# Parity groups for the patch transposes, one region in a pass's last step, separate columns for the coarsest decays, relaid orders

## The edit

- `turn` and `tc` take the patches by the parity of their row and column, so that group k holds the patches that `up` step k reads; `up` steps 0 to 3 each wait for one copy. Groups 0 and 2 each wait for a part of the normalised image.
- The steps are reordered: the last of the nine touches region 1 only. `edge`, `fin` and the last store take region 0 after step 8 and region 1 after step 9.
- The decays of unit 0 get columns at the end of buffer hb[0]. For sample 0 they are computed by one VectorE product (`dl`) and one exponential. For the other samples 16 exponentials stay, which wait for a reduction of the sample before and no longer for its scans.
- For sample 0 the softplus table is loaded before `f1e`.
- The last store of the kernel is split in two, rows 0 to 10 and rows 11 to 27.
- The orders of all four engines' steps are relaid.

```diff
@@ -54,10 +54,11 @@
 REG_ROWS = [(0, 17), (11, 28)]
-UP_STEPS = ([[(a, b)] for a in (1, 2) for b in (1, 2)]
-            + [[(a, 1), (a, 2)] for a in (0, 3)] + [[(1, b), (2, b)] for b in (0, 3)]
-            + [[(0, 0), (0, 3), (3, 0), (3, 3)]])
+UP_STEPS = ([[(a, b)] for b in (1, 2) for a in (1, 2)]
+            + [[(0, 1), (0, 2)]] + [[(1, b), (2, b)] for b in (0, 3)]
+            + [[(0, 0), (0, 3), (3, 0), (3, 3)]] + [[(3, 1), (3, 2)]])
 N_UP = len(UP_STEPS)
+REG_STEPS = [N_UP - 1, N_UP]
 CLAMP = 256.0
 SLOPE = 0.2
 UP_GAIN = 2.0 ** 0.5
@@ -118,6 +119,13 @@
 }
+def tables_for(kind, s):
+    if (kind, s) == ("f1e", 0):
+        return [TABLE_SOFTPLUS]
+    return TABLES.get(kind, [TABLE_LOG, TABLE_SOFTPLUS, TABLE_SILU])
 NARROW = {("f2",): 0, ("f3",): 1, ("v", 0): 0, ("bc", 0): 1, ("v", 1): 0, ("bc", 1): 1,
           ("cen", 0): 0, ("var", 0): 1, ("cen", 1): 0, ("var", 1): 1}
@@ orders (SP, PE, ACT, DVE), all four relaid; of DVE's only the place of the new step is shown @@
...
+ms.1@1 mc.1@1 ms.0@3 mb.1@1 md.1@1 mc.0@3 mx.1@1 sp4.0@0 mb.0@3 mr.0.1@3 mr.1.1@3 sp4.1@0 dl@0 db.0@0 sc.0.0@0 hc.0@0
...
@@ -593,8 +602,8 @@
             if (p, s) in SEEDED:
                 v = NC * SEEDED.index((p, s)) + c
-                return [(layer_shared, v + 1)] if reg else [(layer_edges, 2 * v + 2)]
-            return [(layer_added, 3 * c + 3 - reg if p == FIRST else 3 * NC + 2 * c + reg + 1)]
+                return [(layer_shared, v + 1)] if reg else [(layer_edges, 2 * v + 1)]
+            return [(layer_added, 3 * c + 2 + reg if p == FIRST else 3 * NC + 2 * c + reg + 1)]
@@ -680,6 +689,10 @@
                     BANK[(kind, s, a, reg)] = len(bank_free[reg])
                     bank_free[reg].append(layer_left(a[0], s, a[1], reg))
+        def parity_group(k):
+            return [(i, j) for i in (k % 2, k % 2 + 2) for j in (k // 2, k // 2 + 2)]
@@ -761,6 +774,13 @@
         def seg(buf, lev):
             n = LEN[lev] + 1
             return buf[:, 0:(4, 16, 16)[lev] * n].rearrange("p (n l) -> p n l", l=n)
+        def decays(u):
+            if u == 0:
+                n = 16 * (LEN[2] + 1)
+                return hb[0][:, 2 * n:3 * n]
+            return da[:, :]
@@ -797,6 +817,14 @@
                 def store(s, c):
+                    if (s, c) == (X_KEPT, NC - 1):
+                        top = SHARED[0] * WW
+                        sp.wait_ge(*layer_left(LAST, s, c, 0)[0])
+                        sp.dma_start(chunk(t["out"], s, c)[:, 0:top], x_last(s)[:, c, 0:top]).then_inc(y_stored, 16)
+                        for done in layered(LAST, s, c):
+                            sp.wait_ge(*done)
+                        sp.dma_start(chunk(t["out"], s, c)[:, top:HW], x_last(s)[:, c, top:HW]).then_inc(y_stored, 16)
+                        return
                     for done in layered(LAST, s, c):
                         sp.wait_ge(*done)
                     sp.dma_start(chunk(t["out"], s, c), x_last(s)[:, c, :]).then_inc(y_stored, 16)
@@ -994,11 +1022,11 @@
                     gk = (LAST_GN, FIRST_GN)[p]
                     out = take_ring("turn", s, p, c, k)
-                    if k == 0:
-                        pe.wait_ge(gn_act[gk][c], normed(gk, s))
-                    for j in range(4):
-                        h0 = PATCH0[k]
-                        mm = nc.tensor.transpose(out[0:KP, j * P:(j + 1) * P],
+                    if k in (0, 2):
+                        pe.wait_ge(gn_act[gk][c], gn_at(gk, s, 6) + k // 2)
+                    for n, (i, j) in enumerate(parity_group(k)):
+                        h0 = PATCH0[i]
+                        mm = nc.tensor.transpose(out[0:KP, n * P:(n + 1) * P],
                                                  xp[:, c, j, h0 * TILE:(h0 + TILE) * TILE], ident[:, :])
                     mm.then_inc(turned, 1)
@@ -1012,8 +1040,8 @@
                 def up(s, p, c, u):
                     out = take_ring("up", s, p, c, u)
-                    if u == 0:
-                        pe.wait_ge(turn_copied, 4 * chunk_pass(p, s, c) + 4)
+                    if u < 4:
+                        pe.wait_ge(turn_copied, 4 * chunk_pass(p, s, c) + u + 1)
                     if PASS_SEQ.index((p, s)) == [q for q, _ in PASS_SEQ].index(p) and c == 0 and u == 0:
                         pe.wait_ge(s_kron, 16 * (3 - 2 * p))
@@ -1059,7 +1087,7 @@
                             mm = nc.tensor.matmul(img(ps[:, reg, 0:17 * WW])[:, h + h0:h + h1, w + w0:w + w1],
                                                   ys[0:KP, y % NY, at + n * P:at + (n + 1) * P],
                                                   down_k[1 - p][0:KP, 4 * a + b, h0:h1, w0:w1],
-                                                  start=fresh, stop=(u == N_UP - 1), skip_group_check=True)
+                                                  start=fresh, stop=(u == REG_STEPS[reg] - 1), skip_group_check=True)
                     mm.then_inc(down_sum, 1)
@@ -1363,8 +1391,8 @@
                     if i >= 2 and k == 0:
                         act.wait_ge(up_sum, N_UP * (i - 1))
-                    nc.scalar.copy(xt[0:KP, c, 4 * k:4 * k + 4, :],
-                                   ring("turn", s, p, c, k)[0:KP, :].rearrange("p (j n) -> p j n", n=P)).then_inc(turn_copied, 1)
+                    nc.scalar.copy(xt[0:KP, c, :, :].rearrange("p (i j) n -> p i j n", j=4)[:, k % 2::2, k // 2::2, :],
+                                   ring("turn", s, p, c, k)[0:KP, :].rearrange("p (i j n) -> p i j n", i=2, n=P)).then_inc(turn_copied, 1)
                 def lk(s, p, c, u):
@@ -1377,18 +1405,20 @@
                 def edge(s, p, c):
-                    act.wait_ge(down_sum, N_UP * (chunk_pass(p, s, c) + 1))
+                    i = chunk_pass(p, s, c)
                     image = (x_last(s) if p == LAST else x_of(s))[:, c, :]
                     r0, r1 = SHARED[0] * WW, SHARED[1] * WW
-                    if p == FIRST:
-                        nc.scalar.activation(image[:, r1:HW], ps[:, 1, r1 - r0:17 * WW], ACT.Identity, accum_out=gsum_b[:, 1, c:c + 1]).then_inc(layer_edges, 1)
-                    else:
-                        nc.scalar.copy(image[:, r1:HW], ps[:, 1, r1 - r0:17 * WW]).then_inc(layer_edges, 1)
+                    act.wait_ge(down_sum, N_UP * i + REG_STEPS[0])
                     nc.scalar.copy(image[:, r0:r1], ps[:, 0, r0:r1]).then_inc(layer_middle, 1)
                     if p == FIRST:
                         nc.scalar.activation(image[:, 0:r0], ps[:, 0, 0:r0], ACT.Identity, accum_out=gsum_b[:, 0, c:c + 1]).then_inc(layer_edges, 1)
                     else:
                         nc.scalar.copy(image[:, 0:r0], ps[:, 0, 0:r0]).then_inc(layer_edges, 1)
+                    act.wait_ge(down_sum, N_UP * i + REG_STEPS[1])
+                    if p == FIRST:
+                        nc.scalar.activation(image[:, r1:HW], ps[:, 1, r1 - r0:17 * WW], ACT.Identity, accum_out=gsum_b[:, 1, c:c + 1]).then_inc(layer_edges, 1)
+                    else:
+                        nc.scalar.copy(image[:, r1:HW], ps[:, 1, r1 - r0:17 * WW]).then_inc(layer_edges, 1)
@@ -1463,16 +1493,24 @@
                     if u >= 3:
                         act.wait_ge(scan_done, last_scan(s, u - 1) - 1 + part)
-                    elif u:
-                        act.wait_ge(scan_done, last_scan(s, u - 1))
+                    elif u == 2:
+                        act.wait_ge(scan_done, last_scan(s, 1))
+                    elif u == 1 and s:
+                        act.wait_ge(scan_done, last_scan(s - 1, N_UNIT - 1))
                     elif s:
-                        act.wait_ge(scan_done, last_scan(s - 1, N_UNIT - 1))
-                    v = seg(da, lev)
+                        act.wait_ge(red_done, N_USE * s - 1)
+                    if s == 0 and u == 0:
+                        act.wait_ge(s_kron, N_KRON)
+                    v = seg(decays(u), lev)
                     if part == 0 and u <= 2:
                         nc.scalar.copy(v[:, :, n], zero[:, 0:(16, 16, 4)[u]]).then_inc(pad_done, 1)
                     if q < 2:
                         j = 2 + q
                         act.wait_ge(dx_in[j], 16 * tile_full(s, q, j))
+                        if s == 0 and u == 0:
+                            act.wait_ge(decay_log, 1)
+                            nc.scalar.activation(v[:, :, 0:n], v[:, :, 0:n], ACT.Exp).then_inc(da_done, 1)
+                            return
                         for m in range(16) if q == 0 else range(8 * part, 8 * part + 8):
                             ins = nc.scalar.activation(v[:, m, 0:n], dx_t[:, j, (m % 4) * 2 * n:((m % 4) * 2 + 1) * n], ACT.Exp, scale=a_neg[:, w, m:m + 1])
                     else:
@@ -1727,12 +1765,11 @@
                 def fin(s, p, c, reg):
                     i = chunk_pass(p, s, c)
-                    if reg == 0:
-                        dve.wait_ge(down_sum, N_UP * (i + 1))
                     if p == FIRST:
-                        if reg:
```

(63 more changed lines are left out.)

252 lines of the change are left out of this document (130 added, 122 removed).

## The computation

```python
x = x + conv3x3(relu(mask * gn(x)))
x = x + down2(clip(leaky_relu(up2(gn(x)) + bias) * sqrt(2)))     # FIRST
x = x + mixer(gn(x))
x = x + down2(clip(leaky_relu(up2(gn(x)) + bias) * sqrt(2)))     # LAST

# the mixer, for a branch of length L (784, 196 or 49), 128 channels, 16 states
delta = softplus(dts @ dtw + dtb)
dA  = exp(delta[..., None] * -exp(Al))
dBx = delta[..., None] * Bs * x
h   = h * dA + dBx                     # scan over L
y   = sum_n(h * Cs) + x * D            # then a layer norm
...
out = out1 * silu(z);  return conv1x1(out, out_w, out_b)
```

## Where the time went without the edit

| | |
|---|---|
| median of 3 runs | 808.16 us (805.91 to 808.51) |
| profiled execution, its own time | 806.87 us |
| span of its slowest core | 805.1 us (cores 800.3 to 805.1) |
| PE busy | 743.2 us (92%) |
| DVE busy | 709.0 us (88%) |
| ACT busy | 549.5 us (68%) |
| chain that ended last | PE 47%, DVE 18%, ACT 15%, issue 13%, DMA 6% |

### One profiled run, no edit

One profiled execution on the slowest core, in us unless ns is written; L12 is line 12 of the kernel. 1 busy time (PEld: TensorE's weight loads), 2 busy tenths in 40 slices (PEclk: granted clock), 3 DMA queues, 4 the chain that ended last, 5 costly groups with the idle time before them and its releaser, 6 DMA issues.

```text
span 805.1 us, 11647 instructions; the slowest of 8 cores (800.3 to 805.1 us)
## 1 busy us (share of the span) xinstructions
PE 743.2 (92%) x4328; PEld 512.0 (64%) x4328; DVE 709.0 (88%) x658; ACT 549.5 (68%) x1135; POOL 1.8 (0%) x5
## 2 busy tenths in 40 slices
...
GB/s 220 234 2 1 2 42 207 114 91 151 130 100 69 149 195 1 101 134 187 67 66 124 179 41 100 199 64 79 5 77 250 71 52 195 144 42 21 1 21 40
...
## 3 DMA queue, kind: packets, MB, share of 16 engines
...
## 4 chain that ended last, share of the span: by engine, by line
PE 47%; DVE 18%; ACT 15%; issue 13%; DMA 6%; SPq 1%; DVEq 0%; ACTq 0%
PE ps L1059 10%; PE ps L1023 9%; PE ps L959 7%; DVE hb L1813 7%; PE ps L988 4%; DVE hb L1834 4%; PE ps L1163 3%; DVE hb L1795 3%; ACT da L1477 2%; ACT da L1482 2%; DMA dx_t<-dx 2%; PE ps L1077 2%; PE ps L1001 2%; ACT L1555 2%; ACT ys L1376 2%
## 5 line engine op out<-in xcount | busy, mean ns | idle before, releaser
L1813 DVE TENSOR_TENSOR_SCAN hb<-da,hb 128x1570 f32<-128x1570 f32 (+2 forms) x88 | 286.9, 3275 | 1.3 <-ACT da L1482 0.4
L1059 PEld LDWEIGHTS ps<-down_k,ys 121*128 121x128 f32 x1152 | 144.0, 197 | 20.0 <-DVE ys L1669 10.3
L1059 PE MATMUL ps<-down_k,ys 121*128 121x66 f32 (+2 forms) x1152 | 147.4, 280 | 6.0 <-DVE ys L1669 5.9
L1023 PE MATMUL ps<-xt,up_k 123*121 123x256 f32 (+2 forms) x512 | 147.5, 420 | 5.9 <-ACT ys L1376 3.7
L959 PE MATMUL ps<-pad,conv_w 128*128 128x392 f32 x432 | 150.3, 494 | 0.0
L1834 DVE TENSOR_TENSOR hb<-hb,c_t 128x3136 f32<-128x3136 f32 (+1 forms) x47 | 140.5, 2999 | 0.1
L1376 ACT ACTIVATE ys<-ps 121x512 f32<-121x512 f32 x144 | 84.6, 594 | 66.7 <-PE ps L1023 54.0
L959 PEld LDWEIGHTS ps<-pad,conv_w 128*128 128x128 f32 x432 | 80.2, 189 | 58.2 <-issue 3.4
L1482 ACT ACTIVATE da<-dx_t,a_neg 128x784 f32<-128x784 f32 x128 | 114.0, 943 | 3.8 <-DVE hb L1813 3.7
L1795 DVE TENSOR_TENSOR hb<-dx_t,b_t 128x3136 f32<-128x3136 f32 x32 | 109.3, 3416 | 2.9 <-PE ps L1163 1.8
L1023 PEld LDWEIGHTS ps<-xt,up_k 123*121 123x121 f32 x512 | 79.9, 187 | 39.5 <-ACT ys L1376 16.1
(11 more groups left out here) (231 smaller groups left out, 801.7 us busy)
## 6 DMA issues: line engine op xcount, KB each, us to landing
...
```

Of the source, the lines that this page charges most:

```text
L1023: mm = nc.tensor.matmul(out[0:KP, at:at + len(tiles) * P], up_k[1 - p][0:KP + 2, 4 * a + b, :], x16[0:KP + 2, pa[0]:pa[-1] + 1:2, pb[0]:pb ...
L1059: mm = nc.tensor.matmul(img(ps[:, reg, 0:17 * WW])[:, h + h0:h + h1, w + w0:w + w1], ys[0:KP, y % NY, at + n * P:at + (n + 1) * P], down_k ...
L1813: nc.vector.tensor_tensor_scan(h, a, b, 0.0, ALU.mult, ALU.add).then_inc(scan_done, 1)
```

## Expected

VectorE was taken to bound the kernel from about 120 to 760 us, leaving gains at start, seams and last pass, plus orders: 2.5 + 1 + 1 + 1 + 1 = 6.5 us off 808.2, so 801.7; predicted 801.5, between 794.5 and 808.5.

## Timing with the edit

The kernel now needs 1.3% more time.

The changed kernel takes 1.0134 times the kernel before (95% interval 1.0068 to 1.0200), so about 11 us more than 808.24 us; its four executions gave 815.79 to 843.67 us, median 827.66. A second series of four gave a median of 819.72 us and a ratio of 1.0137 (1.0105 to 1.0169), a narrower interval. The forecast was 801.5 us.

A forecast was written before the change was run, and what follows sets the result against it.

The forecast's parts named there:

- the 1 us of gain for the relaid orders: Shared middle: TensorE's idle stretches show slack of the order, so reordering the engines' steps was given 1 us of gain.
- The 2.5 us of gain from cheaper first decays: Before the first scan: one product, one wide exponential and an earlier softplus table replace 16 small exponentials, saving 2 to 3 us.
- the 1 us at the seams between samples: Between samples: later samples' coarse decays no longer wait for the scans before them, 0.5 to 1.5 us gained in all.
- the way to the slow side: Saturated stretch: ScalarE work ahead of needed decays, waits 3 us longer at each of three seams, about 811 us; slower 0.10.
- The sum: The forecast's adding of its gains over start, seams, last pass and orders: 6.5 us off 808.2 us.
- Last pass: After the last scan: about 1 us from the first upsampling step and about 1 us from the tail.
- the 1 us that the sum had for it: End of the last pass: one region's addition (0.65 us) and two fifths of the last store leave the tail, about 1 us.
- The other 1 us: Last pass: the first upsampling step waits for one turn copy instead of four, only about 1 us to be won.

## Review

### Why the prediction was wrong

The forecast was 801.5 us, with 74% for faster; the kernel became slower, by a ratio of 1.0134 (1.0068 to 1.0200).

The step of the forecast that failed first is the 1 us of gain for the relaid orders: they put the first scan 5 to 7 us later and made the stretch behind it 2 to 3 us longer. Two more terms failed with it. The 2.5 us of gain from cheaper first decays came to nothing, and the 1 us at the seams between samples, from the decays' own columns, was a loss of 5.3 us under the old orders.

**The main cause is a wait at the start.** In the relaid ScalarE order two sums over images that are still being loaded stand ahead of the copies of the convolution's results out of PSUM, and the relaid load order sends one of those images last. On core 1 ScalarE stood 17.5 us at that load, until 41.6 us, and the copy came at 44.1 us (on the mean of the cores at 42.8 us, before at 38.5). VectorE's sums followed it, TensorE was idle 3.9 us and then ran twelve products in 4.27 us at a granted clock of 0.50, where twelve like them took 2.42 us. The first scan started at 125.0 us and not at 119.8 (in a second series at 127.0). With those two sums put behind the copies and nothing else altered, the kernel took 811.5 us, a ratio of 1.0050 (1.0029 to 1.0072), and the first scan started at 120.2 us: about 7 us of the 11 us lost. The late load and the one sum that needs it, put into the kernel before, gave a ratio of 1.0056 (1.0031 to 1.0082) and a first scan at 125.2 us. The prediction gave the orders 1 us of gain from TensorE's idle stretches in the middle of the kernel; it didn't work out, in front of the first scan, what each engine's list would now wait for. This wait is the largest part of the miss but not all of it: without it the kernel is still slower than before and not faster. The prediction did name the new orders as the way to the slow side, at about 811 us, but placed the loss at the seams.

The Trainium skill, page "TensorE: Matmul & The Clock Gate", section "Architectural detail: the array is 16× 32×32, not 1× 128×128", calls the queues of ScalarE and VectorE strictly first in, first out. The traces agree: ScalarE did nothing until the load had landed at 41.6 us and made the copy at 44.1, though with the two sums moved away the same copy started at 37.7 us (core 1 of both).

**The remaining 4 us lie between the first and the last scan, and are in part the new orders, in part orders and columns together.** That stretch grew from 617.9 to 622.5 us at nearly the same VectorE work (608.1 and 608.8 us), so mostly as idle time, 9.8 to 13.8 us. Of the 4.6 us, 2.6 fall between sample 0's first scan and sample 1's (151.9 to 154.5 us) and 1.8 between sample 1's and sample 2's (158.8 to 160.6). The first of these is the new orders' doing: that part took 154.5 us in all five profiled executions with them, with the own columns and without, and 151.8 to 152.4 in the four with the old ones. VectorE waits there for ScalarE, 0.65 us for decays and 1.55 us for activations that its clips read, on the mean of the eight cores; in the kernel before it had neither wait. Core 1 of the changed kernel:

```profile
192.60 3.43 DVE L1865 TENSOR_TENSOR_SCAN hb<-da,hb 128x1570 f32<-128x1570 f32 x1 [0.66 <-ACT da L1520]
...
216.95 0.43 DVE L1707 TENSOR_SCALAR ys<-ys 121x512 f32<-121x512 f32 x1 [0.52 <-ACT ys L1404]
...
227.10 0.43 DVE L1707 TENSOR_SCALAR ys<-ys 121x512 f32<-121x512 f32 x1 [0.64 <-ACT ys L1404]
...
235.58 0.43 DVE L1707 TENSOR_SCALAR ys<-ys 121x512 f32<-121x512 f32 x1 [0.40 <-ACT ys L1404]
```

Behind sample 0's part VectorE also waits longer for TensorE's reductions, 5.1 us over the whole stretch where it was 2.8. No single pair of swapped steps was tried here; which of them make the loss is open. Nor can the 1.8 us of sample 1's part be put down to one thing: it took 162.2 us with all of the new code under the old orders, 160.6 with all of the change, and 163.0 under the new orders without the columns.

**Start, forecast 2 to 3 us gained: nothing was gained.** The sum took the 16 small exponentials of the first decays (3.63 us on the chain) as time that the path would lose. In the kernel before they ran beside VectorE's own steps. Core 3 of it, ScalarE and then VectorE:

```profile
115.91 3.73 ACT L1477 ACTIVATE da<-dx_t,a_neg 128x49 f32<-128x49 f32 x16
```

```profile
118.44 0.95 DVE L1790 TENSOR_TENSOR hb<-b_t,dx_t 128x784 f32<-128x784 f32 x1
...
119.68 1.82 DVE L1813 TENSOR_TENSOR_SCAN hb<-da,hb 128x800 f32<-128x800 f32 x1 [0.28 <-ACT da L1477]
```

VectorE waited 0.28 us for them, so that was about all there was to win, and the new product put 0.97 us into VectorE's list. Under the old orders the first scan began at 120.8 us with the product, the wide exponential and the early table, at 121.0 us without them, and at 119.8 in the kernel before; with the new orders and the two sums moved back it began at 120.2. A chain shows one of two branches that end together; the wait in front of the scan gave the size.

**Seams, forecast 0.5 to 1.5 us gained: the sign depends on the orders.** The decays' own columns end a wait for VectorE's scans but begin one for TensorE's reduction, which still reads the same buffer. Under the old orders, at sample 1's seam on one core, ScalarE stood 2.8 us at it, VectorE then waited 0.74 us for the decays and 3.17 us for another reduction, and from the first to the last scan it took 620.4 us with the columns and 615.1 without. Under the new orders it took 622.5 us with them and 628.1 without. The prediction took only the wait that goes away.

**Last pass, forecast 2 us gained: 1.5 us measured.** After the last scan the changed kernel takes 63.5 us a core (63.1 in the second series), before 65.0. The chain that ended last, the kernel before and then the changed kernel:

```profile
796.55 4.40 PE ps L1059 x40
800.95 0.02 issue
800.97 0.66 DVE xa L1749
```

```profile
806.34 4.43 PE ps L1087 x40
810.77 0.02 issue
810.80 0.65 DVE xa L1787
```

From the end of TensorE's last product to the end of the span it is 3.1 us (813.9 - 810.77) where it was 4.1 (805.1 - 800.95): one addition of 0.65 us and part of the store are gone, the 1 us that the sum had for it. The other 1 us, for a first upsampling step that waits for one copy, came out at 0.5 to 0.9 us by what is left, and was not tried by itself.

**The parity groups and the earlier region are not to blame.** With these and the split store alone under the old orders, two executions took 804.86 and 805.08 us, beside 807.16 to 808.56 for the kernel before; two are too few for an interval. So a gain of some 3 us of the forecast 6.5 may lie in this part of the change, and the relaid orders and the columns hid it.
